# First stage of a graph network: the attention output's transposes placed between the two hops of the batch ahead

### Which function is being tuned?

```python
q = einsum('c,bcn->bn', wq, x); k = einsum('c,bcn->bn', wk, x)
scores = q[:, None, :] + k[:, :, None]
scores = where(scores > 0, scores, 0.01 * scores)
att = softmax(scores, axis=-1)
agg = einsum('bcn,bmn->bcm', x, att)
out0 = relu(einsum('oc,bcm->bom', wm, agg) + bm[None, :, None])
x = layernorm(x + out0)                                        # wm = adj
out1 = einsum('bnf,nm->bmf', x, adj * adj) + bias              # the hop
x = layernorm(x + out1)
# two more layers (kernel similarity attention) follow
```

### What was edited?

On TensorE the transposes of batch n move from the start of turn n+1 to the end of turn n, between the two hops of batch n-1. The hops share bank 0 (the last one keeps banks 0 and 1); transposes and y use banks 1 and 2. The residual `s0` is split one turn earlier, into two buffers (`s02`) and one row chunk at a time. The orders on ScalarE, VectorE and GpSimd follow, and the turns' loop gives the hint on its back edge.

```diff
-        s02 = sb("s02", [P, 2, NC, N], F32R)
+        s02 = [sb(f"s02_{i}", [P, 2, NC, N], F32R) for i in range(2)]
-        Y_BANK = (1, 0, 2, 1)
-        OUT_BANK = (0, 2)
+        Y_BANK = (1, 2, 0, 1)
+        OUT_BANK = (1, 2)
+        HOP_BANK, LAST_HOP_BANK = (0, 0), (0, 1)
-            with engine.Fori(2, BATCH // 2 - 1) as half:
+            with hinted_loop(nc, engine, 2, BATCH // 2 - 1) as half:
...
 # GpSimd
             def turn(n, par, before, earlier, earliest, coming, later):
-                for c in range(NN):
-                    e_low(n, par, c)
+                e_low(n, par, 3)
                 if before:
+                    s0_low(n - 1, 1 - par, 1)
                     first_rstd(n - 1)
-                    s0_low(n - 1)
                 if earlier:
                     second_scalars(n - 2)
                 if later:
                     split_x(n + 2)
+                if coming:
+                    e_low(n + 1, 1 - par, 0)
+                    e_low(n + 1, 1 - par, 1)
+                s0_low(n, par, 0)
+                if coming:
+                    e_low(n + 1, 1 - par, 2)
...
 # ScalarE
             def turn(n, par, before, earlier, earliest, coming, later):
-                e_high(n, par, 2)
+                if coming:
+                    y_high(n + 1, 1 - par, 0)
                 e_high(n, par, 3)
                 if coming:
-                    y_high(n + 1, 1 - par, 0)
-                if before:
-                    s0_high(n - 1, 0)
-                if coming:
                     y_high(n + 1, 1 - par, 1)
-                if before:
-                    s0_high(n - 1, 1)
-                if coming:
                     y_high(n + 1, 1 - par, 2)
                     y_high(n + 1, 1 - par, 3)
...
                 if coming:
                     e_high(n + 1, 1 - par, 0)
                     e_high(n + 1, 1 - par, 1)
+                s0_high(n, par, 0, before)
+                s0_high(n, par, 1, before)
                 if before:
                     hop_out(n - 1, 1 - par, 1)
+                if coming:
+                    e_high(n + 1, 1 - par, 2)
...
 # VectorE
             def turn(n, par, before, earlier, earliest, coming, later):
-                if before:
-                    first_residual(n - 1, 0)
-                    first_residual(n - 1, 1)
-                    s0_row_stats(n - 1, 0)
                 if coming:
                     y_low(n + 1, 1 - par, 0)
                 if before:
+                    s0_row_stats(n - 1, 0)
+                if coming:
+                    y_low(n + 1, 1 - par, 1)
+                if before:
                     s0_row_stats(n - 1, 1)
                 if coming:
-                    y_low(n + 1, 1 - par, 1)
                     y_low(n + 1, 1 - par, 2)
...
-                if before:
-                    hop_low(n - 1)
                 if earlier:
                     hop_row_stats(n - 2, par, 1)
                     second_moments(n - 2)
+                if before:
+                    hop_low(n - 1)
                 denominators(n)
                 if coming:
-                    for c in range(NN):
-                        e_max(n + 1, c)
+                    e_max(n + 1, 0)
+                    e_max(n + 1, 1)
+                first_residual(n, 0)
+                first_residual(n, 1)
+                if coming:
+                    e_max(n + 1, 2)
+                    e_max(n + 1, 3)
...
 # TensorE
                     if c == 3:
                         pe.wait_ge(y_lo, NN * m + 1)
-                    elif c == 0:
-                        pe.wait_ge(y_lo, NN * m)
+                    elif c == 2:
                         if hopped:
                             pe.wait_ge(s1_ready, NC * (m - 2))
-                    elif before:
-                        pe.wait_ge(s0_ready, NC * (m - 2) + c)
+                    else:
+                        if c == 0:
+                            pe.wait_ge(y_lo, NN * m)
+                        if before:
+                            pe.wait_ge(s0_ready, NC * (m - 2) + c + 1)
...
             def turn(n, par, before, earlier, earliest, coming, later):
-                if before:
-                    attention_out(n - 1, 0, earlier)
-                    attention_out(n - 1, 1, earlier)
                 if coming:
                     y_chunks(n + 1, before, earlier)
...
                 if before:
-                    hops(n - 1, coming)
+                    hop(n - 1, 1 - par, 0, coming)
+                attention_out(n, 0, coming)
+                attention_out(n, 1, coming)
+                if before:
+                    hop(n - 1, 1 - par, 1, coming)
```

More of the change, by code:

```diff
@@ L134, in attention_and_hop @@
     LO_ROW = 32
-    ident, ones, ones_r = setup["ident"], setup["ones"], setup["ones_r"]
+    ident, ones_r = setup["ident"], setup["ones_r"]
     with ExitStack() as ctx:
@@ L330, in first_rstd, with s0_low @@
                 nc.gpsimd.tensor_tensor(rstd[:, 0], ve[:, 0], nhalf[:], ALU.pow).then_inc(rstd_ready, 1)
-            def s0_low(m):
-                pool.wait_ge(s0_hi, NC * m + NC)
-                nc.gpsimd.tensor_tensor(s02[:, LO], s0[:], s02[:, HI].bitcast(F32), ALU.subtract).then_inc(s0_lo, 1)
+            def s0_low(m, par, c):
+                pool.wait_ge(s0_hi, NC * m + c + 1)
+                nc.gpsimd.tensor_tensor(s02[par][:, LO, c], s0[:, c], s02[par][:, HI, c].bitcast(F32),
+                                        ALU.subtract).then_inc(s0_lo, 1)
             def second_scalars(m):
@@ L353, in turn @@
                     split_x(n + 2)
+                if coming:
[4 more added lines that the diff above has]
+                    e_low(n + 1, 1 - par, 2)
             split_x(0)
             split_x(1)
+            for c in range(3):
+                e_low(0, 0, c)
             turns(pool, turn)
+            s0_low(BATCH - 1, 1, 1)
             first_rstd(BATCH - 1)
-            s0_low(BATCH - 1)
             second_scalars(BATCH - 2)
@@ L391, in outputs, with s0_high @@
                                          scale=rden[:, i:i + 1]).then_inc(oT_ready, 1)
-            def s0_high(m, c):
+            def s0_high(m, par, c, hopped=True):
                 act.wait_ge(s0_ready, NC * m + c + 1)
-                nc.scalar.activation(s02[:, HI, c], s0[:, c], ACT.Copy).then_inc(s0_hi, 1)
+                if hopped:
+                    act.wait_ge(hop_full, NC * (m - 1))
+                nc.scalar.activation(s02[par][:, HI, c], s0[:, c], ACT.Copy).then_inc(s0_hi, 1)
             def hop_high(m):
                 act.wait_ge(rstd_ready, m + 1)
+                act.wait_ge(hop_full, NC * m)
                 for c in range(NC):
@@ L402, in hop_high, with hop_out @@
                                          scale=rstd[:, 0, c:c + 1]).then_inc(hop_hi, 1)
-            def hop_out(m, par, c):
+            def hop_out(m, par, c, banks=HOP_BANK):
                 act.wait_ge(hop_full, NC * m + c + 1)
-                nc.scalar.activation(s1[par][:, c], ring[:, c], ACT.Copy).then_inc(s1_ready, 1)
+                nc.scalar.activation(s1[par][:, c], ring[:, banks[c]], ACT.Copy).then_inc(s1_ready, 1)
             def second_norm(m, par):
@@ L450, in _ @@
             exponentials(0)
-            e_high(0, 0, 0)
-            e_high(0, 0, 1)
+            for c in range(3):
+                e_high(0, 0, c)
             turns(act, turn)
-            for c in range(NC):
-                s0_high(BATCH - 1, c)
             second_norm(BATCH - 3, 1)
@@ L459, in _ @@
             for c in range(NC):
-                hop_out(BATCH - 1, 1, c)
+                hop_out(BATCH - 1, 1, c, LAST_HOP_BANK)
             second_norm(BATCH - 1, 1)
@@ L539, in first_residual @@
                 if c == 0:
-                    dve.wait_ge(s0_lo, m)
+                    dve.wait_ge(s0_lo, NC * m)
                 nc.vector.scalar_tensor_tensor(out=s0[:, c], in0=ring[:, OUT_BANK[c]], scalar=nbm[:, c:c + 1], in1=x_res[:, c],
@@ L618, in _ @@
             for c in range(NC):
-                first_residual(BATCH - 1, c)
                 s0_row_stats(BATCH - 1, c)
@@ L677, in attention, with attention_out @@
                     ins.then_inc(agg_full, 1)
-            def attention_out(m, c, earlier, coming=True):
+            def attention_out(m, c, coming):
                 if c == 0:
                     pe.wait_ge(oT_ready, NN * m + NN)
[L682 to L690, removed]
+                    if coming:
+                        pe.wait_ge(y_lo, NN * (m + 1) + NN)
+                    else:
+                        pe.wait_ge(s0_ready, NC * m)
                 for i in range(NN):
@@ L694, in attention_out, with hop @@
                 ins.then_inc(o_full, 1)
-            def hops(m, coming):
-                for i in range(NC):
+            def hop(m, par, i, coming, banks=HOP_BANK):
+                if i == 0:
                     if coming:
-                        pe.wait_ge(y_lo, NN * (m + 2) + 2 * i + 2)
```

(26 more changed lines are left out.)

### What does the profiler show before the change?

One profiled execution on the slowest core, in us unless ns is written; L12 is line 12 of the kernel. 1 busy time (PEld: TensorE's weight loads), 2 busy tenths in 40 slices (PEclk: granted clock), 3 DMA queues, 4 the chain that ended last, 5 costly groups with the idle time before them and its releaser, 6 DMA issues.

```text
span 1850.1 us, 32065 instructions
## 1 busy us (share of the span) xinstructions
PE 1793.8 (97%) x9048; PEld 1509.0 (82%) x9048; DVE 1521.7 (82%) x4568; ACT 927.5 (50%) x1914; POOL 710.8 (38%) x685
## 2 busy tenths in 40 slices
PE   6999999999999999999999999999999999999995
PEld 6899999998578888888888887678888888888874
DVE  5888888888568888888888887588888888888876
ACT  4777777776434444444444444344444444444442
POOL 4788788887212332222332222032222232222221
PEclk8999999999999999999999999999999999999997
DMA  2233233236246666676666667266666666667644
GB/s 82 92 119 119 102 122 116 102 125 211 66 115 175 156 161 175 158 164 161 166 157 166 164 158 167 89 155 173 158 167 161 173 159 167 165 162 165 176 127 142
DMA packets 440761, 269.98 MB, mean 146 GB/s; under 512 B 288363, under 2 KB 362859, under 8 KB 440716
## 3 DMA queue, kind: packets, MB, share of 16 engines
q1 hardware_dynamic: 440716, 269.43, 55.4%
HBM read 168.63 MB, written 100.73 MB: 146 GB/s over the span
## 4 chain that ended last, share of the span: by engine, by line
PE 52%; issue 9%; DVE 7%; DMA 2%; POOL 2%; ACT 1%; SPq 0%; POOLq 0%; DVEq 0%; ACTq 0%
PE l_ring L1503 19%; PE l_ring L1545 12%; PE wide L1582 11%; PE l_ring L1549 9%; DMA half_blocks<-l_turned 1%; POOL l_xT L1071 1%; DVE l_uT L1222 1%; DVE l_t_l L1430 1%; DVE l_turned L1356 1%; DVE l_half L1376 1%; DMA l_halfT<-half_blocks 1%; POOL l_rstd L1059 1%; DVE l_v L1222 1%; DVE l_turned L1366 0%; PE l_ring L1528 0%
## 5 line engine op out<-in xcount | busy, mean ns | idle before, releaser
L1503 PE MATMUL l_ring<-l_wvo,l_xT 128*128 128x512 f32 x1536 | 358.9, 389 | 0.2 <-DVE l_v L1222 0.2
L1066 POOL TENSOR_TENSOR l_kT<-l_kT 128x512 fp32r<-128x512 f32 x64 | 82.6, 1291 | 694.0 <-ACT l_kT L1139 694.0
L1503 PEld LDWEIGHTS l_ring<-l_wvo,l_xT 128*128 128x128 f32 x1536 | 288.1, 188 | 60.8 <-DVE l_v L1222 1.0
L1103 ACT ACTIVATE l_uT<-l_ring 128x512 fp32r<-128x512 f32 x256 | 151.5, 595 | 274.3 <-PE l_ring L1549 274.3
L1582 PE MATMUL wide<-l_uT,l_xT 128*128 128x512 f32 x1024 | 237.3, 389 | 0.0
L1222 DVE TENSOR_TENSOR l_uT<-l_ring,l_uT 128x512 fp32r<-128x512 f32 x256 | 168.2, 677 | 69.2 <-ACT l_uT L1103 65.9
L1582 PEld LDWEIGHTS wide<-l_uT,l_xT 128*128 128x128 f32 x1024 | 192.2, 188 | 39.9
L1503 PE MATMUL l_ring<-l_v,l_kT 128*128 128x512 f32 x768 | 187.1, 393 | 13.1 <-issue 11.9
L673 PE MATMUL wide<-a_y,a_e 128*128 128x258 f32 x1536 | 194.7, 286 | 0.4 <-POOL a_e L323 0.4
L673 PEld LDWEIGHTS wide<-a_y,a_e 128*128 128x128 f32 x1536 | 190.3, 192 | 0.7 <-POOL a_e L323 0.7
L1503 PEld LDWEIGHTS l_ring<-l_v,l_kT 128*128 128x128 f32 x768 | 145.7, 190 | 44.5 <-issue 12.3
(11 more groups left out here) (146 smaller groups left out, 3308.2 us busy)
## 6 DMA issues: line engine op xcount, KB each, us to landing
l_x_tr<-out_x SPq DMA_DIRECT2D x128, 256.0 KB, 4.6
half_blocks<-l_turned SPq DMA_DIRECT2D x256, 128.0 KB, 2.8
l_halfT<-half_blocks SPq DMA_DIRECT2D x64, 512.0 KB, 4.6
l_s<-out_x SPq DMA_DIRECT2D x32, 1024.0 KB, 5.9
out_x<-l_s SPq DMA_DIRECT2D x64, 512.0 KB, 5.7
a_x_in<-in_x SPq DMA_DIRECT2D x32, 512.0 KB, 3.4
a_x_res<-in_x SPq DMA_DIRECT2D x32, 512.0 KB, 4.2
out_x<-a_yout SPq DMA_DIRECT2D x32, 512.0 KB, 2.8
```

Of the source, the lines that this page charges most:

```text
L1066: nc.gpsimd.tensor_tensor(lo, kT[:, b].rearrange("p q x t -> p x q t"), hi.bitcast(F32), ALU.subtract).then_inc(kT_ready, 1)
L1103: nc.scalar.activation(target(name, par)[HI], ring[:, order.bank(name)], ACT.Copy).then_inc(hi_ready, 1)
L1503: ins = nc.tensor.matmul(ring[:, bank], lhs(l, k), rhs(r, k), start=(n == 0), stop=(n == 3 * len(ks) - 1))
```

### What were the times without the change?

| | |
|---|---|
| time, median of 3 runs | 1868.97 us (1868.12 to 1876.11) |
| the profiled execution: its own time / its span | 1851.94 us / 1850.1 us |
| PE busy, share of the span | 1793.8 us, 97% |
| DVE, ACT, POOL busy | 82%, 50%, 38% |
| first stage, 250 to 400 us: PE, DVE, ACT, POOL busy of 150 us | 147.13, 131.38, 114.13, 122.05 us |
| PEld waits for the hop's copy ahead of the products y, 100 to 760 us | 11.7 us in 24 waits |

### Did it help?

Run time stayed within half a per cent, down by 0.29%.

| | before | after |
|---|---|---|
| time, median of 20 runs each, side by side | 1867.70 us (1861.40 to 1876.11) | 1861.98 us (1856.97 to 1868.28) |
| ratio | 1 | 0.9971, 95% interval 0.9961 to 0.9982 |
| profiled execution, its own time / its span | 1851.94 / 1850.1 us | 1863.80 / 1862.0 us |
| one turn of the first stage, median | 13.84 us | 13.62 us |
| second stage starts at, in the profiled execution | 483.6 us | 476.0 us |

The kernel became 0.29% faster, about 5.4 us. The span of the profiled execution points the other way, and it may not be read for the change: the first stage ends 7.6 us earlier, while the second stage, whose code is the same, took 1366.5 us in the profile of before and 1386.0 us in that of after (1365 to 1374 us in the nine other profiles of this study).

What follows compares the result with a forecast made beforehand. Nearly always busy TensorE was taken to set the time; gaps of about 0.8 us against 0.49 add 0.3 us a turn, some 9 us, 11 with a little VectorE delay, giving 1880 us, between 1862 and 1894.

Steps and rivals of the forecast that it cites:

- its one gap of 0.49 us ahead of the products y: On TensorE, next batch's weight loads waited 0.49 us for the copy emptying the second hop's bank; the change removes that wait.
- The gain is at most 0.2 us a turn: First stage: at least 0.2 us of gap stays, so at most some 0.2 us in about 29 turns, 6 us.
- A new wait stands ahead of the transposes: On TensorE, transposes after the first hop wait for the attention output's four scalings; at least 0.2 us of gap stays.
- The bank of the first product comes free about 0.4 us too late for the fourth: On ScalarE, the second hop's copy and a 0.59 us rounding precede the first product's rounding, freeing its bank 0.4 us late.
- VectorE's new order delays the first hop by 0.6 us: On VectorE, the low part of the hop's weights comes behind the second moments, which alone would delay the first hop 0.6 us.
- the shorter shift gives about 1 us back: On VectorE, the 1.36 us shift ended with GpSimd's 2.40 us subtraction, now in halves; about 1 us of this chain may go.
- The sum: gaps of about 0.8 us against 0.49, 0.3 us more a turn: TensorE's gaps per first-stage turn: 0.3 us longer, some 9 us in all, 11 with a little VectorE delay.
- The case on the other side, 1862 us: Strongest opposite case: the fourth product does not wait, the shift is short, the gap shrinks to 0.2 us, giving 1862 us.

### Why was the prediction wrong?

The forecast was 1880 us, slower; measured were 1861.98 us, and the kernel of before took 1867.70 us beside it. The main cause of the gain: a turn of the first stage (one of its 32 batches) fell from 13.84 to 13.62 us, 28 times, because a shift on VectorE, an operation on 128x4 numbers, is no longer held up by GpSimd's subtraction of the rows (0.22 us for 1.36 us), and with that a ring of waits over GpSimd and VectorE no longer sets the turn. With the subtraction made whole again and put back to its old place, and everything else of the change kept, the shift took 1.62 us, the turn 14.77 us, and the kernel was 1.36% slower than before. The turns carry this account, and not the total, which moves by some us without them: the kernel before with the loop's hint alone took 3 us more at the same turn.

- *TensorE sets the time, and its one gap of 0.49 us ahead of the products y is what can be won.* This was the wrong reading. The gap was real, but it was slack. In the kernel before with the copy that empties the hop's bank one rounding earlier, so that it ended 0.4 us ahead of y, the turn stayed at 13.83 us. With GpSimd's remainder of x in halves as well, the gap was gone altogether, and the turn was 13.98 us, 0.14 us longer than before, by just what the halves added on GpSimd. With an operation of 0.20 us taken off GpSimd the turn fell, though by 0.09 us alone, as VectorE then came later than GpSimd. In the kernel before, GpSimd had no free time in 13.84 us: it worked 11.4 us and waited 2.5 us for VectorE, which itself was held by GpSimd. A 97% busy TensorE hid that: the shortest times that the parts of its turn took in either kernel add up to 13.05 us, 0.8 us less than the turn.
- *The gain is at most 0.2 us a turn.* It was 0.21 to 0.22 us, but by luck. A gap of 0.49 us of which at least 0.2 us stays would have left 0.29 us and not 0.2; and in the traces 0.79 us went and some 0.6 us came.
- *A new wait stands ahead of the transposes, until the attention output is scaled.* Right: 0.33 us, where the forecast took at least 0.2 and, as its sum of 0.8 us seems to say, some 0.4.
- *The bank of the first product comes free about 0.4 us too late for the fourth.* Right in mechanism: it cost 0.27 us, and with one rounding on ScalarE moved behind that of the first product the changed kernel's turn fell by another 0.2 us to 13.42 us.
- *VectorE's new order delays the first hop by 0.6 us, and the shorter shift gives about 1 us back.* Both sizes were near: in the kernel before with VectorE's new order and that earlier copy, the shift still held, the first hop stood 0.71 us; the shift shrank by 1.14 us. But the forecast booked the two against each other and counted a small loss; in the changed kernel the low part of the hop's weights was ready at 290.18, before TensorE's hop at 290.47, so nothing was lost.
- *The sum: gaps of about 0.8 us against 0.49, 0.3 us more a turn.* This is the step that failed, and the first point is why. On the side of what is removed the view lists 0.49 us, but the stretch from the second hop to y shrank by 0.79 us (transposes 1.46 to 0.82, second hop 1.66 to 1.51), since 0.15 us in the second hop's part and 0.1 us within the transposes' loads went too, which the view does not list as idle time. On the side of what is added, 0.55 us came for 0.8 (0.27 us in the products y, 0.28 us ahead of the transposes), and 0.04 us in the aggregation. The balance is 0.2 us less and not 0.3 us more.
- *The case on the other side, 1862 us.* The time is the measured one, but the way is not: the shift got short, yet the fourth product did wait, and the gaps came to 0.55 us and not 0.2.

On the hold, the Trainium skill's page "SBUF — State Buffer" says in its section "Who interferes with whom" that a VectorE instruction with two inputs in SBUF contends with a GpSimd instruction that reads SBUF, and in its section "Summary: rules for kernel authors" that the second one to issue waits until the first finishes. The traces agree for the long operations: the shift, which reads two tensors in SBUF, ended at 281.23 us and the subtraction at 281.21 us in the kernel before, and near 280.4 us both in the kernel with the whole subtraction. They do not for GpSimd's power of 128x2 numbers: in the changed kernel the shift started at 287.77 us inside it (287.46 to 288.16 us) and still took 0.22 us.

What stays open: no run took the hold away from the kernel before with all else left as it was, so how much of the 0.2 us the new order on TensorE brings by itself is not shown. The halves were not tried with TensorE's order of before, where the rows are ready only in the turn after.

### What carries over to other kernels?

A wait on the busiest engine says where slack collects, not what sets the period of a loop. Before a change is priced by that wait, follow each of the other engines once around the turn: an engine that only works or waits for something that waits for it is in a closed ring, and its sum should be compared with the turn. A tiny operation of over a microsecond that ends together with a long one on another engine may belong to that ring; cutting the long one in two and moving it was worth 1.15 us a turn here in the changed order. What pays depends on what sets the turn: while the ring stood, moving a copy on ScalarE gave 0.01 us a turn, and once it was gone, moving a rounding there gave 0.20 us.

### What did the runs show of the hardware?

VectorE's shift was held in the same way when it had one tensor operand in SBUF, with a stride of 2, and its two scalars in SBUF: 1.26 us, ending at 272.78 us with the subtraction's end at 272.75 us. The Trainium skill's page "SBUF — State Buffer" names in the section "Who interferes with whom" `tensor_scalar` among the operations that can enter a mode with two ports and then contend; the trace shows the hold, and not the mode. An operation of the same kind with its input in PSUM was not held: in the kernel before the four products of scores ran at 0.73 us each from 283.43 us, beside GpSimd's remainder of x (284.42 to 286.82 us).

The hold may go the other way too. GpSimd's second power took 0.69 us in the kernel before, and 0.86 us in the changed one, where it started at 289.46 us into VectorE's two operations on the hop's weights (289.30 to 290.18 us). It took 0.86 us in all five kernels of this study in which it met these two operations, and 0.69 us in the six others.
